# Key-weight times query products on 64 array rows per head instead of a zero-padded query

### What is the reference?

```python
q = (query @ Wq.T + bq).reshape(B, H, 1, HD)                       # B=512, H=4, HD=64
k = (history @ Wk.T + bk).reshape(B, S, H, HD).transpose(0, 2, 1, 3)
logits = jnp.einsum('bhqd,bhkd->bhqk', q, k) / jnp.sqrt(jnp.float32(HD))
```

### Which lines change?

The zero-padded query `q_x`, its clearing and its two VectorE evictions are removed. Each step now makes two products with 64 contracted rows each, one for each head of a block, from the upper and the lower 64 partitions of the plain query `q_e`, into banks 7 and 6. ScalarE copies bank 7 and VectorE copies bank 6. There are four such steps, and each waits for both copies of the step before. The bias products wait for ScalarE's `q_kept` where they waited for VectorE's `q_ready`.

```diff
@@ buffers
-        q_x = early[:, 0:2 * C * B].rearrange("p (r c b) -> p r c b", r=2, c=C)
-        q_e = early[:, 2 * C * B:3 * C * B].rearrange("p (c b) -> p c b", c=C)
+        q_e = early[:, 0:C * B].rearrange("p (c b) -> p c b", c=C)
@@ GpSimd, ahead of its first quad
-            pool.wait_ge(kq_kept, H * C)
+            pool.wait_ge(kq_kept, C * C)
+            pool.wait_ge(kq_kept_v, C * C)
@@ TensorE, bias_part
-                pe.wait_ge(q_ready, C)
+                pe.wait_ge(q_kept, C)
@@ TensorE, prepare_heads
-                for h in range(H):
+                for t in range(C):
                     for c in range(C):
-                        i = h * C + c
-                        if i >= 2:
-
-                            pe.wait_ge(kq_kept, i - 1)
-                        mm(bank[7 - i % 2][:, :], wk_n[:, h // 2, c * P:(c + 1) * P],
-                           q_x[:, h % 2, h // 2, :]).then_inc(kq_done, 1)
+                        i = t * C + c
+                        if i >= 1:
+
+                            pe.wait_ge(kq_kept, i)
+                            pe.wait_ge(kq_kept_v, i)
+                        for r in range(2):
+                            side = slice(r * HD, (r + 1) * HD)
+                            ins = mm(bank[7 - r][:, :], wk_n[side, t, c * P:(c + 1) * P], q_e[side, t, :])
+                        ins.then_inc(kq_done, 1)
@@ TensorE, step 1
-                    pe.wait_ge(kq_kept, H * C)
+                    pe.wait_ge(kq_kept, C * C)
+                    pe.wait_ge(kq_kept_v, C * C)
@@ ScalarE, keep_heads
-                for i in range(H * C):
+                for i in range(C * C):
                     act.wait_ge(kq_done, 1 + i)
-                    h, c = i // C, i % C
-                    act.copy(view(kq, c * B * H + h, [(H, B)]), bank[7 - i % 2][:, :]).then_inc(kq_kept, 1)
+                    t, c = i // C, i % C
+                    act.copy(view(kq, c * B * H + 2 * t, [(H, B)]), bank[7][:, :]).then_inc(kq_kept, 1)
@@ VectorE, clearing and query
-            for zeros in (w2T[:, :], q_x[:, :, :, :], bk_x[:, :, :], w3_x[:, :], p_w[:, :, :]):
+            for zeros in (w2T[:, :], bk_x[:, :, :], w3_x[:, :], p_w[:, :, :]):
...
-            for t in range(C):
-                dve.wait_ge(q_kept, 1 + t)
-                for r in range(2):
-                    side = slice(r * HD, (r + 1) * HD)
-                    ins = dve.tensor_scalar(q_x[side, r, t, :], bank[5 + 2 * t][side, :], inb_c[side, t:t + 1],
-                                            None, ALU.add)
-                ins.then_inc(q_ready, 1)
@@ VectorE, keep_heads, behind outb_x and ahead of own_din
+                for i in range(C * C):
+                    dve.wait_ge(kq_done, 1 + i)
+                    t, c = i // C, i % C
+                    dve.tensor_copy(view(kq, c * B * H + 2 * t + 1, [(H, B)]), bank[6][:, :]).then_inc(kq_kept_v, 1)
```

More of the change, by code:

```diff
@@ L176, in rec_kernel @@
         query_kept, q_kept, kq_kept, mix_kept = sem("query_kept"), sem("q_kept"), sem("kq_kept"), sem("mix_kept")
-        w1T_ready, u_ready, w2T_ready, bk_ready, mask_ready, q_ready, qbk_rows, own_ready, outb_ready, b_mix_ready = (
-            sem("w1T_ready"), sem("u_ready"), sem("w2T_ready"), sem("bk_ready"), sem("mask_ready"), sem("q_ready"),
+        kq_kept_v = sem("kq_kept_v")
+        w1T_ready, u_ready, w2T_ready, bk_ready, mask_ready, qbk_rows, own_ready, outb_ready, b_mix_ready = (
+            sem("w1T_ready"), sem("u_ready"), sem("w2T_ready"), sem("bk_ready"), sem("mask_ready"),
             sem("qbk_rows"), sem("own_ready"), sem("outb_ready"), sem("b_mix_ready"))
@@ L781, in _ @@
                 dve.tensor_scalar(dst, src, sign1, None, ALU.mult).then_inc(w1T_ready, 1)
-            dve.wait_ge(cleared_v, 5)
+            dve.wait_ge(cleared_v, 4)
             for r in range(2):
```

### What did one profiled run look like?

One profiled execution on the slowest core, in us unless ns is written; L12 is line 12 of the kernel. 1 busy time (PEld: TensorE's weight loads), 2 busy tenths in 40 slices (PEclk: granted clock), 3 DMA queues, 4 the chain that ended last, 5 costly groups with the idle time before them and its releaser, 6 DMA issues.

```text
span 306.4 us, 6146 instructions
## 1 busy us (share of the span) xinstructions
PE 289.9 (95%) x2360; PEld 155.7 (51%) x2360; DVE 192.0 (63%) x411; ACT 111.8 (36%) x200; POOL 71.4 (23%) x103
## 2 busy tenths in 40 slices
PE   5669999999999999999999999999999999999993
PEld 4334355454545565554646464655555555635462
DVE  4735248667676765576858566776767655775523
ACT  3222844252525252523434333425252524323310
POOL 6100044020202030255302030285030300670000
PEclk9958999999999999999999999999999999999999
DMA  7977266034343334161626161443525250000000
GB/s 178 206 210 195 54 192 202 3 101 116 96 121 107 109 95 124 43 164 28 156 56 175 39 180 34 107 107 81 150 59 155 61 153 0 0 17 0 2 2 17
DMA packets 30446, 29.84 MB, mean 97 GB/s; under 512 B 2464, under 2 KB 30240, under 8 KB 30432
## 3 DMA queue, kind: packets, MB, share of 16 engines
q1 hardware_dynamic: 28976, 28.45, 35.3%
q0 software_dynamic: 272, 0.89, 0.9%
q10 hardware_dynamic: 1184, 0.30, 0.5%
HBM read 29.11 MB, written 0.52 MB: 97 GB/s over the span
## 4 chain that ended last, share of the span: by engine, by line
PE 77%; issue 9%; DMA 6%; POOL 3%; DVE 2%; ACT 1%; SPq 0%; POOLq 0%; DVEq 0%
PE psum L374 57%; PE psum L473 14%; DMA hist<-in_history_dram 6%; PE psum L561 3%; PE psum L535 2%; PE psum L542 2%; ACT kq L684 1%; POOL y L344 1%; DVE qhT L855 1%; DMA out_dram<-y 1%; POOL zn L335 0%; POOL zn L347 0%; SPq L231 0%; POOL zn L340 0%; POOL zn L338 0%
## 5 line engine op out<-in xcount | busy, mean ns | idle before, releaser
L855 DVE TENSOR_TENSOR qhT<-hT,qT 128x800 f32<-128x800 f32 x64 | 72.2, 1166 | 14.3 <-ACT hT L693 14.3
L693 ACT COPY hT<-psum 128x800 f32<-128x800 f32 x64 | 51.2, 828 | 74.6 <-PE psum L473 74.6
L473 PE MATMUL psum<-ident,hist 100*128 100x100 f32 x512 | 54.0, 255 | 5.3 <-DMA hist<-in_history_dram 5.3
L473 PEld LDWEIGHTS psum<-ident,hist 100*128 100x128 f32 x512 | 48.1, 143 | 13.5 <-DMA hist<-in_history_dram 6.9
L374 PE MATMUL psum<-hT,w1T 128*64 128x400 f32 x256 | 50.8, 519 | 0.7 <-DVE small L889 0.7
L374 PE MATMUL psum<-qhT,w1T 128*64 128x400 f32 x256 | 48.4, 499 | 0.0
L698 ACT ACTIVATE h<-psum,b_s 128x400 f32<-128x400 f32 x32 | 19.0, 594 | 78.9 <-PE psum L374 78.9
L302 POOL COPY kq_quad<-kq 128x256 f32 (+1 forms) x16 | 6.4, 398 | 136.2 <-PE psum L374 102.2
L861 DVE TENSOR_TENSOR h<-psum,u 128x400 f32<-128x400 f32 x32 | 18.4, 575 | 23.9 <-PE psum L374 23.0
L873 DVE SCALAR_TENSOR_TENSOR h<-h,columns_c 128x400 f32<-128x400 f32 x32 | 20.3, 635 | 17.5 <-ACT h L698 17.5
L374 PE MATMUL psum<-hist,p_w 100*32 100x256 f32 x512 | 30.9, 382 | 0.3 <-DVE p_w L913 0.3
(11 more groups left out here) (130 smaller groups left out, 271.1 us busy)
## 6 DMA issues: line engine op xcount, KB each, us to landing
hist<-in_history_dram SPq DMA_DIRECT2D x32, 800.0 KB
hist<-in_query_dram SPq DMA_DIRECT2D x1, 512.0 KB, 4.5
woT<-in_wo_t_dram SPq DMA_DIRECT2D x1, 512.0 KB, 11.7
rows_b<-in_rows_dram POOLq DMA_DIRECT2D x1, 384.0 KB, 8.6
out_dram<-y POOLq DMA_DIRECT2D x3, 128.0 KB, 2.1
w_n<-in_w_t_dram ACTq DMA_DIRECT2D x1, 256.0 KB, 7.1
wqT<-in_wq_t_dram SPq DMA_DIRECT2D x1, 256.0 KB, 6.4
hist<-in_wk_dram SPq DMA_DIRECT2D x1, 256.0 KB, 16.5
```

The lines of the kernel that those rows point to most:

```text
L473: ins = pe.transpose(bank[2 * ab + c][:, t * TR:(t + 1) * TR], hist[0:TR, k, (2 * r + ab) * NK + t, c * P:(c + 1) * P], ident[0:TR, 0:TR])
L693: act.copy(view(hT, (((k % 2) * 2 + r) * C) * 2 * GR + ab * GR, [(2 * GR, C), (1, GR)]), psum[:, 2 * ab:2 * ab + 2, 0:GR]).then_inc(hT_rea ...
L855: dve.tensor_tensor(view(qhT, off, dims), view(hT, (k % 2) * 2 * C * 2 * GR + off, dims), qT[:, :, bass.ds(g * GB, GB)].unsqueeze(3).to_br ...
```

### What were the times without the change?

| what | value |
|---|---|
| time, median of three runs (lowest, highest) | 307.27 us (307.04, 308.34) |
| span of the profiled execution | 306.4 us |
| TensorE matmul busy | 289.9 us, 95% |
| VectorE busy | 192.0 us, 63% |
| ScalarE busy | 111.8 us, 36% |
| mean granted TensorE clock | 0.982 |
| share of the chain that ended last: ScalarE's copies of kq (L684) | 4.0% of its first 80 us |

### What happened to the run time?

Slower: a run takes 0.7% more time than it did.

The kernel after takes 309.65 us (median of 20 executions, 308.28 to 312.46), the kernel before, run beside it, 308.26 us (306.66 to 310.13). The ratio is 1.007, 95% interval 1.0047 to 1.0094, which is +2.2 us (+1.4 to +2.9) on 308.26 us. The means of the 20 executions are 310.17 and 308.05 us, while the medians lie only 1.39 us apart. In eighteen of the executions after, TensorE's granted clock averaged 0.966 to 0.975 over the whole run; in the two others it averaged 0.985, and these were the fastest (308.28 and 308.31 us), level with the kernel before.

What follows compares the result with a forecast made beforehand. It took the TensorE-bound loop as untouched and the prologue's transposes as moving the end. Cancelling gains and losses gave 307.1 us, a halved clock +1.7 to +3.3 us; without an explicit sum it predicted 309.1 us, range 306.9 to 311.2.

Steps and rivals of the forecast that it cites:

- a loss as the likelier side: Whole kernel: a clock fall or non-overlapping halves held more likely than not; slower by over 0.5% given 0.54.
- The change acts in the prologue and moves the end one for one: Prologue, between mask products and group 1's first transposes: whatever moves those transposes moves the end equally; the pooled loop is untouched.
- The two 64-row products run side by side, so a step is 1.14 us of product and 1.08 us of copy: Key-query steps: overlapping halves plus copy and two hand-overs make a step 2.28 us, as before; products end some 0.9 us earlier.
- With the clock held the change is worth -0.3 to +0.1 us: Prologue at full clock: VectorE copies before evicting masks, which the transposes await, so the earlier product end is not gained.
- the 0.9 us that the products gain: End of the key-query products: they finish some 0.9 us earlier if the two 64-row halves run side by side.
- The clock halves because TensorE idles 1.1 us in each step: Key-query steps: about 1.1 us idle in each 2.28 us may halve the clock, costing +1.7 to +3.3 us.
- TensorE had full clock while busy 7.54 of 8 us, and half in a stretch with 5.10 of 8: Two profile windows of the kernel before, cited as grounds for doubting that the clock holds after the change.
- Two steps would cost 0.8 us more each: Key-query steps, if the clock halves within them: two of the steps take 0.8 us more each.
- the out-projection products up to 1.5 us more: Products behind the key-query steps, if the clock halves: up to 1.5 us more, within the total of +1.7 to +3.3 us.
- Products that do not run side by side would cost about +3 us: Key-query steps: halves that do not overlap add about 0.85 us to each of four steps, about +3 us.

### Why was the prediction right, and where its reason was not?

The kernel became slower by 0.7% (0.47% to 0.94%), 309.65 us. The prediction named 309.1 us, a range of 306.9 to 311.2, and a loss as the likelier side; direction and size came out so. The main cause of the measured outcome is that TensorE's granted clock falls from 2.4 to 1.2 GHz in the middle of the four key-query steps: the last two pairs of products take 2.09 us each where 1.14 us would do, +1.9 us of a net +2.15 us on the way from the first of these products to the steady loop. When ten transposes were put into the gap of each of the first three steps, everything else left as after the change, the clock stayed at 1.00 and the time was that of the kernel before (ratio 1.0009, 0.9991 to 1.0027). In the timed executions, too, this filling is worth 1.9 us (+0.3 us against the kernel before in place of +2.2).

Point by point:

- *The change acts in the prologue and moves the end one for one.* Right. From the first-layer products on, the profiles of both kernels and of all six variants run 264.9 to 265.0 us to the end.
- *The two 64-row products run side by side, so a step is 1.14 us of product and 1.08 us of copy.* Right in the product: 1.14 us for both. The Trainium skill, "TensorE: Matmul & The Clock Gate", section "Why this matters for your kernels", says that products with few contracted rows run concurrently when each lies in its own group of rows; this trace agrees, with 1.14 us for a pair at 64 rows against 1.95 us for a pair at 128 rows in the same place. The step was taken too short by 0.1 us: the wait for two engines' copies took 0.14 us to hand over, not 0.04, which makes it 2.37 us rather than 2.28. (The 2.28 us before were the two products of one head, not of a pair of heads; the sum is not touched by that.)
- *With the clock held the change is worth -0.3 to +0.1 us, because the evictions of the masks, queued on VectorE behind its new copies, eat the 0.9 us that the products gain.* Nearly. With the gaps filled the timed difference was +0.3 us (-0.3 to +0.8) and the profiled way +0.42 us. The gain was 0.53 us, since the steps were longer than put, and the late masks cost 0.95 us (4.84 us from the last product to the loop in place of 3.89).
- *The clock halves because TensorE idles 1.1 us in each step.* The fall was right; idle time as its whole reason is the step that failed. Zero-padded pairs of 128 rows with the same 1.24 us of idle time behind each of them kept the clock at 1.00, with TensorE busy 2.60 of 4 us. The kernel before with 64-row products alone, recorded busy 3.55 of 4 us and with no longer gaps than before, lost it and 4.7 us. One product of 128 rows per step in place of a pair of 64 rows lost it as the change does. And 64-row pairs with little wait between them, from a second pair of banks, kept it, in a stretch of only 4.4 us. An account that fits all of these is that the change halves what the array is given between two copies: the copies still set the pace, and the zero rows that were dropped were work to the clock. That dropping the rows alone takes the clock down is shown; the rest of the account is argued, as no run shows what the clock counts.
- *TensorE had full clock while busy 7.54 of 8 us, and half in a stretch with 5.10 of 8.* These two windows could not carry the reason. The first is one of full-height products, and the recorded busy time counts a product with half of the rows the same. In the second the clock had fallen ahead of the idle time in it: in the windows of 1 us of the kernel before (busy time of PE, PEld, DVE, ACT and POOL, clock, DMA share, GB/s) it goes to half at about 15.7 us with TensorE at work, 1.8 us after work had resumed behind a gap of 2.36 us.

```profile
15.00:16.00 1.00, 1.00 (x10) 0.71 (x10) 0.21 (x1) 1.00 (x2) 0.00 (x0) 0.87 0.87 279
16.00:17.00 1.00, 1.00 (x6) 0.24 (x2) 1.00 (x2) 0.41 (x1) 0.00 (x0) 0.50 0.68 230
```

- *Two steps would cost 0.8 us more each, and the out-projection products up to 1.5 us more.* The first was 0.95 us each. The second did not come on top: those products did run partly at the half clock (2.56 us in place of 1.89), but they ended at 43.6 us together with the masks, for which the transposes had to wait in any case. The terms add up to +1.3 to +3.2 us, where the prediction wrote +1.7 to +3.3; the measured +2.2 us lies within either.
- *Products that do not run side by side would cost about +3 us.* This did not occur. The zero-padded pairs, which run one behind the other in the same steps, show its price: +3.8 us (+3.2 to +4.4).

So there is some luck in the size: the idle time was only a part of the reason, and the fall came all the same. By recorded busy time alone, the kernel before with 64-row products would have been safe, and it lost 4.7 us.

The Trainium skill, the same page, section "A second HAM failure mode: psum-queue depth-cycling", tells of a kernel that cycles through PSUM banks and in which short idle times of TensorE between groups of products made the clock go up and down. The kernel after has such idle times, 1.24 us in each step, and its clock fell. But the run with full pairs and the same idle times, clock 1.00 in every window of these steps, shows that here the idle times alone were not enough.

One point stays open. In the kernel before, holding the masks back by itself cost 1.0 us (0.4 to 1.6) in the timed executions, of which its profile shows 0.2 us. So the share of the late masks in the timed loss is known only from the profiles.

### What carries over to other kernels?

Work that is useless to the result can still be useful to the clock: before zero padding is cut from products that are paced by another engine, ask what the array will have left to do between the copies, and read the granted clock of that stretch afterwards. A product made cheaper is worth little while its copy sets the pace: with the clock held, the four steps ended only 0.5 us earlier. The same change with a second pair of banks, which takes most of that wait away, made the kernel 0.8% faster (0.992, 0.9895 to 0.9946). And an engine that is handed a new task ahead of an old one delays whoever waits for the old one: VectorE's mask evictions were off the chain of waits before, and with the gaps filled they were on it, for 0.95 us.

### What did the runs show of the hardware?

- The recorded busy time of TensorE does not tell whether its clock will hold. In the kernel before with 64-row products it fell to half in a stretch in which the engine was recorded busy 3.55 of 4 us with no gap above 0.3 us; with zero-padded pairs of 128 rows it held at 2.60 busy of 4 us, with gaps of 1.24 us.
- A strided copy from PSUM costs both engines the same: 512 columns of float32, written four elements apart, took ScalarE 1.06 us and VectorE 1.05 us (medians of four in the kernel after), where ScalarE's copy of 512 adjoining columns in the same stretch took 0.59 us.
